# An FFN bias taken from a 129th column of the FFN's products instead of six one-column products

**Trace summary.** How to read it: one execution, slowest core, us unless ns; L and a number is a source line. 1 busy time by engine, 2 the same in 40 slices (tenths; PEclk the granted TensorE clock), 3 DMA queues, 4 the chain that set the end, 5 groups by cost and what they waited for, 6 DMA issues and landing times. The chain is left out here.

```text
span 298.6 us, 10645 instructions; the slowest of 8 cores (296.9 to 298.6 us)
## 1 busy us (share of the span) xinstructions
PE 255.0 (85%) x4348; PEld 188.8 (63%) x4348; DVE 194.7 (65%) x386; ACT 195.6 (65%) x405; POOL 148.2 (50%) x156
## 2 busy tenths in 40 slices
PE   2775537999999999899999999999999999997654
PEld 1553214476786776677767678676886677865553
DVE  0288537468595794775958868588586794875123
ACT  2352244466978859578697786886968859577253
POOL 0000726947659366575593754937649274380000
PEclk9995555799999999999999999999999999999955
DMA  5339902011422415414234242340510502003000
GB/s 116 101 84 280 330 24 65 20 45 39 110 72 80 118 40 133 122 37 126 72 97 127 71 127 72 72 112 8 134 63 22 127 3 56 5 2 74 2 0 18
DMA packets 14495, 23.94 MB, mean 80 GB/s; under 512 B 2736, under 2 KB 6512, under 8 KB 14448
## 3 DMA queue, kind: packets, MB, share of 16 engines
q1 hardware_dynamic: 14448, 23.27, 29.4%
HBM read 17.47 MB, written 0.13 MB: 59 GB/s over the span
## 5 line engine op out<-in xcount | busy, mean ns | idle before, releaser
L973 POOL TENSOR_TENSOR qk<-qk 128x512 f32<-128x512 f32 x48 | 61.5, 1281 | 39.1 <-DVE qk L1411 39.1
L1411 DVE TENSOR_TENSOR qk<-psum,tab 128x1024 f32<-128x1024 f32 x48 | 58.5, 1219 | 9.6 <-ACT sqr L1257 9.2
L986 POOL TENSOR_TENSOR qk<-qk,rn 128x512 f32<-128x512 f32 x48 | 49.0, 1043 | 9.0 <-ACT rn L1268 7.5
L966 POOL TENSOR_TENSOR wl<-wraw,wh 128x512 fp32r<-128x512 f32 x20 | 25.6, 1278 | 24.5 <-ACT wh L1242 24.5
L149 ACT ACT_TABLE_LOAD x27 | 34.6, 1283 | 2.3 <-PEq L104 1.2
L1257 ACT ACTIVATE sqr<-psum 128x512 f32<-128x512 f32 x48 | 28.4, 592 | 8.1 <-PE psum L1020 8.1
L1418 DVE TENSOR_REDUCE ss<-sqr 128x8 f32<-128x512 f32 x48 | 31.4, 674 | 0.0
L1314 ACT COPY oT<-psum 128x512 f32<-128x512 f32 x24 | 14.0, 586 | 22.1 <-PE psum L1043 21.5
L1043 PE MATMUL psum<-ident,qk 128*128 128x128 f32 x192 | 27.4, 283 | 0.3 <-POOL qk L986 0.3
L1032 PE MATMUL psum<-wv,xs 128*64 128x512 f32 x96 | 26.9, 637 | 0.8 <-DVE qk L1411 0.8
L1018 PE MATMUL psum<-wh,xh 128*128 128x512 f32 x48 | 22.9, 478 | 4.9 <-DVE xl L1399 4.1
(11 more groups left out here) (168 smaller groups left out, 527.3 us busy)
## 6 DMA issues: line engine op xcount, KB each, us to landing
wraw<-in_w_qk SPq DMA_DIRECT2D x24, 256.0 KB, 3.9
v_even<-v_odd SPq DMA_DIRECT2D x36, 130.0 KB, 2.4
wv<-in_w_v SPq DMA_DIRECT2D x12, 256.0 KB, 3.5
wo<-in_w_o SPq DMA_DIRECT2D x12, 256.0 KB, 3.0
w<-in_w SPq DMA_DIRECT2D x12, 170.5 KB, 3.2
w<-in_w SPq DMA_DIRECT2D x6, 192.0 KB, 3.9
v_even<-v_odd SPq DMA_DIRECT2D x12, 65.0 KB, 2.1
win<-in_w_in_t SPq DMA_DIRECT2D x1, 321.0 KB, 4.3
```

Source lines behind the costliest of these rows:

```text
L966: nc.gpsimd.tensor_tensor(wl[:, layer % 2, qk_columns(k)], wraw[:, layer % 2, qk_columns(k)], wh[:, layer % 2, qk_columns(k)].bitcast(F32) ...
L973: nc.gpsimd.tensor_tensor(c, c, s[:, :, ::-1, :], ALU.add).then_inc(rope_added[k], 1)
L986: nc.gpsimd.tensor_tensor(h, h, w, ALU.mult).then_inc(qk_done[k], 1)
L1411: nc.vector.tensor_tensor(qk[:, k, :, :].rearrange("p w (h d) -> p w h d", d=DH), src, table, ALU.mult).then_inc(roped[k], 1)
```

**Starting point.**

| | before |
|---|---|
| time, median of 3 runs | 316.0 us (302.02 to 323.92) |
| time of the profiled execution | 300.49 us |
| its span on the slowest core | 298.6 us (cores: 296.9 to 298.6) |
| TensorE matmuls busy | 255.0 us, 85% |
| VectorE busy | 194.7 us, 65% |
| ScalarE busy | 195.6 us, 65% |
| GpSimd busy | 148.2 us, 50% |
| mean granted TensorE clock, slowest core | 0.920 |

**Task.**

```python
def ffn_layer(x, g, bln, W1, b1, W2, b2):
    mu = x.mean(-1, keepdims=True)
    var = ((x - mu) ** 2).mean(-1, keepdims=True)
    xn = (x - mu) / jnp.sqrt(var + 1e-05) * g + bln
    hg = xn @ W1 + b1
    a, gate = jnp.split(hg, 2, -1)
    return a * jax.nn.gelu(gate, approximate=False) @ W2 + b2
for i in range(6):
    x = attn_layer(shift_tokens(x), ...) + x
    x = ffn_layer(shift_tokens(x), ln_g[i], ln_b[i], W1[i], b1[i], W2[i], b2[i]) + x
```

**Patch.** The normalised input of the FFN, `fx`, gets two buffers of 129 columns, one for even units and one for odd. In even units the 129th column of the buffer is `ln_b` of the layer, copied there by GpSimd one body ahead, and the FFN's own products run over 129 columns. So the column of the product with `ln_b` lies behind each block of 128 tokens, in both banks, and the blocks are 129 columns apart. The six one-column products are gone. VectorE adds `b1` in the body of the FFN, in two halves of two instructions: gates after the gate products, which the gelu waits for, and the linear half after the linear products, both ahead of `hidden`.

```diff
-    fx = sb(ctx, "fx", [P, P])
+    fx = sb(ctx, "fx", [P, 2, P + 1])
...
+        def bias_column(n):
+            if n % 2:
+                return
+            if n == 0:
+                pool.wait_ge(loaded["shared"], 32)
+            else:
+                pool.wait_ge(f_mm, N_F * (n - 2) + F_LINEAR)
+            nc.gpsimd.tensor_copy(fx[:, 0, P:P + 1], cols[:, n // 2, C_B:C_B + 1]).then_inc(column_set, 1)
...
                 rope_norm(n - 1, 2)
                 rope_norm(n - 1, 3)
+                bias_column(n - 1)
                 split_low(n - 1, 1)
...
-        def bias(n, c):
...
-            for k in range(2):
-                first_col, rows = k * DIM_INNER + c * P, P if c < HC - 1 else HLAST
-                mm = nc.tensor.matmul(a_bank[0:rows, HC * (P + k) + c:HC * (P + k) + c + 1], w1[:, layer % 2, first_col:first_col + rows],
-                                      cols[:, layer, C_B:C_B + 1], start=True, stop=True, skip_group_check=True)
-            mm.then_inc(bias_mm, 1)
...
                 rows = P if c < HC - 1 else HLAST
-                mm = nc.tensor.matmul(dst[0:rows, c * P:(c + 1) * P],
-                                      w1[:, layer % 2, first_col + c * P:first_col + c * P + rows], fx[:, :],
+                width = P + 1 if n % 2 == 0 else P
+                mm = nc.tensor.matmul(dst[0:rows, c * (P + 1):c * (P + 1) + width],
+                                      w1[:, layer % 2, first_col + c * P:first_col + c * P + rows], fx[:, n % 2, 0:width],
                                       start=True, stop=True, skip_group_check=True)
...
             pe.wait_ge(f_norm, n + 1)
+            if n % 2 == 0:
+                pe.wait_ge(column_set, n // 2 + 1)
             ffn_in(n, f_bank, DIM_INNER).then_inc(f_mm, 1)
...
                 score(n - 1, 1)
-                bias(n - 1, 0)
                 transpose_p(n - 1, 0)
-                bias(n - 1, 1)
...
                 attend(n - 1, 0)
-                bias(n - 1, 2)
                 transpose_p(n - 1, 1)
...
             act.wait_ge(f_mm, N_F * n + F_GATES)
-            act.wait_ge(bias_done, n // 2 + 1)
+            act.wait_ge(bias_done[0], n // 2 + 1)
...
-        def full_bias(n):
+        def full_bias(n, k):
             layer = n // 2
             if n % 2:
                 return
-            dve.wait_ge(bias_mm, HC * (layer + 1))
+            dve.wait_ge(f_mm, N_F * n + (F_GATES, F_LINEAR)[k])
+            bank_, first, col = ((f_bank, HC, C_B1G), (a_bank, 0, C_B1A))[k]
             for r, c in ((slice(0, P), slice(0, HC - 1)), (slice(0, HLAST), slice(HC - 1, HC))):
...
+                ins = nc.vector.tensor_tensor(b1[r, layer % 2, first:first + HC][:, c],
+                                              bank_[r, 0:HC * (P + 1)].rearrange("p (c w) -> p c w", w=P + 1)[:, c, P],
+                                              cols[r, layer, col:col + HC][:, c], ALU.add)
+            ins.then_inc(bias_done[k], 1)
...
             dve.wait_ge(f_mm, N_F * n + F_LINEAR)
-            dve.wait_ge(bias_done, n // 2 + 1)
+            dve.wait_ge(bias_done[1], n // 2 + 1)
...
             if live(n - 2):
+                full_bias(n - 2, 0)
+                full_bias(n - 2, 1)
                 hidden(n - 2)
...
                 normalise(n - 1, 1)
-                full_bias(n - 1)
```

More of the change, by code:

```diff
@@ L840, in build_layers @@
     res1 = sem(ctx, "res1")
-    bias_mm = sem(ctx, "bias_mm")
-    bias_done = sem(ctx, "bias_done")
+    column_set = sem(ctx, "column_set")
+    bias_done = sems("bias_done", 2)
     f_act = sem(ctx, "f_act")
@@ L1332, in gelu @@
             act.wait_ge(f_mm, N_F * n + F_GATES)
-            act.wait_ge(bias_done, n // 2 + 1)
+            act.wait_ge(bias_done[0], n // 2 + 1)
             for c in range(HC):
                 rows = P if c < HC - 1 else HLAST
-                ins = nc.scalar.activation(gl[0:rows, c, :], f_bank[0:rows, c * P:(c + 1) * P], ACT.Gelu,
+                ins = nc.scalar.activation(gl[0:rows, c, :], f_bank[0:rows, c * (P + 1):c * (P + 1) + P], ACT.Gelu,
                                            bias=b1[0:rows, n // 2 % 2, HC + c:HC + c + 1])
@@ L1474, in norm_apply @@
             dve.wait_ge(f_act, N_ACT * n + A_RSTD)
-            nc.vector.scalar_tensor_tensor(out=fx[:, :], in0=f_bank[:, 0:P], scalar=column(n, C_G), in1=fr[:, :],
+            nc.vector.scalar_tensor_tensor(out=fx[:, n % 2, 0:P], in0=f_bank[:, 0:P], scalar=column(n, C_G), in1=fr[:, :],
                                            op0=ALU.mult, op1=ALU.mult).then_inc(f_norm, 1)
@@ L1486, in hidden @@
                 rows = slice(0, P if c < HC - 1 else HLAST)
-                ins = nc.vector.scalar_tensor_tensor(out=hd[rows, c, :], in0=a_bank[rows, c * P:(c + 1) * P],
+                ins = nc.vector.scalar_tensor_tensor(out=hd[rows, c, :], in0=a_bank[rows, c * (P + 1):c * (P + 1) + P],
                                                      scalar=b1[rows, n // 2 % 2, c:c + 1], in1=gl[rows, c, :], op0=ALU.add,
```

**Predicted.** The prediction took TensorE's order of work, busy 85% of the span, as the bound. 3.9 us off for the columns less 0.6 us for the gelu gave 3.3 us off, about 1%; forecast 312.5 us, range 297 to 319.

**Outcome.** Run time went down by 1.7%.

The kernel with the 129th column takes 296.19 us (median of 4 runs, 295.94 to 297.04). Against the undisturbed runs of before, 301.66 and 302.02 us, the ratio is 0.9828, with a 95% interval of 0.9806 to 0.985: 1.7% faster, some 5.2 us. (The medians alone, 301.84 and 296.19 us, lie 5.65 us apart, which is inside that interval.) Before also had runs of 316.0 and 323.92 us, in a slower state of the chip that the comparisons leave out.

The account below looks back on a forecast made before the run.

Parts of the forecast that it names:

- The columns: Attention bodies, up to the third query-key projection: six one-column products push TensorE back 0.65 us a layer, 3.9 us off.
- The gelu's wait: FFN of even units: the gelu must wait for VectorE's two short bias additions; 0.1 us per layer, 0.6 us added.
- the strongest way to slower: Even units: gelu, hidden product, residual wait about 1 us longer, adding some 6 us, to 322; slower over 2%: 0.11.

**Why the prediction was right in its cause and too small in its size.**

The direction and the cause were right. The six one-column products stood in the way of TensorE, and taking them out of its order is what made the kernel faster: with these products alone put back into the kernel after, unread by anybody, it took 302.29 us and not 296.19, and was as slow as before (1.0015 of it, 0.9993 to 1.0038). The range, 297 to 319, missed the measured 296.19, and the forecast gain of 3.3 us was 5.2 (ratio 0.9828). Three terms made that.

**The columns: 0.65 us a layer forecast, 0.84 measured.** The step that failed is where the push was read off. The prediction compared bodies (one pass of the main loop, from one centring product of the norm to the next) with and without columns, but only up to the third query-key projection, and took 5.17 - 4.52 us. That is not the point where TensorE's delay reaches the end of the body. Without columns this projection waits about 0.18 us for VectorE's rotation, which reads the bank that it writes; with columns TensorE comes too late to wait. So 0.18 us of the push don't show there, and 0.65 + 0.18 is 0.83 us. The prediction took such waits to hide part of the products' time; the path goes past this one. The last pair of columns stands ahead of the transposes of the probabilities. ScalarE copies what they give, and the second weighted sum waits for the copy. Before the change ScalarE stood idle 0.26 us there, waiting for the transposes, and the copy came 0.86 us later in the body than after the change. With only that last pair put back into the kernel after, the body grew by 0.25 us: it was not filled into a wait. Of the whole path, a body with columns and one without differ by 19.47 - 18.62 = 0.85 us in the kernel before; the trace held the number, and the comparison stopped too early. That 0.85 meets 0.84 so closely is in part luck: it also holds 0.08 us of VectorE's old addition, and the body without columns 0.06 us of that addition's after-effect.

The Trainium skill ("TensorE: Matmul & The Clock Gate", section "Back-to-back issue gap") says that in a stream of weight loads and matmuls the spacing is set by both, some 81 ns for 128 columns. The traces, in float32, agree in kind, with longer times: twelve records of 129 columns hold TensorE 116.33 - 114.89 = 1.44 us until its next work starts, 120 ns each, and with the products put back, four one-column records hold it 0.36 and 0.47 us, 90 and 118 ns each. Within a group, one record follows another after 112 ns where the weights have 128 columns, with one column and with 129 alike; for one column with weights of 85 columns it is 76 ns. So one column is not much cheaper than 129 here: the weights loaded for it are the same, and for one column the time goes with their width.

**VectorE's old addition: not in the sum, 0.14 us a layer measured.** It was small, but ahead of the head sums, the last rotation and the residual of a body in VectorE's order, and the centring product of the norm waits for that residual. With the addition alone moved into idle time, the body with the columns fell from 19.47 to 19.39 us and the next from 18.62 to 18.56. Six layers make about 0.8 us. The prediction had this addition only where it was new, not where it went away.

**The gelu's wait: 0.6 us forecast, none measured.** Its size was right, 0.13 us later in each even unit, but both ways out of the gelu had slack. ScalarE's copy of the transposed queries, next in its order, waited for TensorE anyway, and it starts 5.71 us into the body where it was 5.72. By the other way, the hidden product and the FFN's second products, the second scores on TensorE do start 0.13 us later (7.99 us into the body, 7.86 before). But the transposes of the probabilities behind them had waited for ScalarE's exponentials, and they start at 8.81 us where it was 8.86. The slack is used up now: with the addition for the gates done twice, the scores come another 0.13 us later, the transposes start at 8.91 us, and the body grows by 0.11 us. So the strongest way to slower that was named, a gelu 1 us late in each unit, would have counted, but nothing came near that delay.

The sum by the runs is 6 x 0.84 + 6 x 0.14 = 5.9 us, and 5.2 us came. About 0.9 us is lost to a cost that the prediction didn't have: over eleven bodies the kernel after lies 2.2 us above its undisturbed bodies on the median core, the kernel before 1.3, in one profiled execution of each. Part of this is places where TensorE stops in the middle of a group of products for over 0.5 us without waiting for any engine: 6 on the eight cores before, 12 after. That they are waits for instructions is inferred from when they end and where they move (the last section), not shown by a run that takes them away.

The centre of the forecast, 312.5 us, was set against 316.0, the median of all runs of before. Set against 302 us, the forecast gain of 3.3 us would have given 298.7, and the 5.2 us that came the measured time.

**What to carry to other kernels.**

When a loop has bodies with a piece of work and bodies without, compare whole periods, from one event of the main engine to its next occurrence, over all cores: that distance holds the cost on the path, while a distance to some point inside stops ahead of later waits. Where each product loads weights of its own, one with a single column can hold TensorE as long as one with 129 (112 ns a record for both here), so it belongs as an added column in a product that is made anyway. A short operation is best put where its engine waits for another one. The slack behind it can be measured by doing it twice. Its delay can leave by more than one way, through the next work of its engine and through what reads its result, and the rows tell which one hands it on.

**What the runs showed of the hardware.**

Stops of TensorE move when the number of its instructions changes. In the traces of all six kernels there are 68 places on the eight cores where it stops for over 0.5 us in the middle of one group of products (the weighted sums, the transposes), up to 1.92 us. Every one of them ends 1.1 to 1.6 us after a 16 KB transfer of the instruction queue has landed; such transfers are some 6.5 us apart in the loop. The three kernels with all six products (4348 matmul records) have all their stops between 124 and 127 us, the two without (4276 records) most of theirs between 101 and 108 us and between 217 and 221. There were 6 in the kernel before, 12 after, and 23 with one pair of columns back, and that run lies 2.7 us further above its undisturbed bodies than the kernel after, on the median core. The Trainium skill ("Runtime: NRT & Kernel Launch", section "Instruction fetch mechanics") has instructions refilled in blocks of 16 KiB, and the cost of crossing a block boundary "mostly hidden". The sizes agree with the transfers in these traces; the stops suggest that here the cost isn't always hidden. That stays an inference from when they end and from how they move: no run here takes the transfers away.
